# Two CIN layers on one core: products 2,048 wide, layer 0's squares three blocks ahead, x split four blocks at a time

## The diff under test

- A product instruction of VectorE covers all four quarters of the hidden rows (128x2048) instead of two (128x1024). Of the four products of a block, two go to PSUM (`zb`) and two to SBUF (`za`); the low parts stay 1,024 wide, the rounding of `zb` too.
- 12 of the 16 product tiles are split (11 before), 4 stay whole (5 before). GpSimd's two low parts of `za` are both 1,024 wide.
- GpSimd forms the squares three blocks ahead of layer 1 (two before), with `low_a` of layer 1 between a square and its low part. The matmuls of layer 0 stay two blocks ahead.
- The rest of layer 0's products and the split x (`xs`) are formed once for four blocks, two halves side by side on the partitions: 4 loads and 4 copies in 4 KB runs (8 transfers for four blocks), in place of two loads of 2 KB runs in each block. GpSimd's two instructions for it are 1,024 wide, once in four blocks.
- Layer 0's output rows are permuted on the host, so that hidden rows lie on every second partition; each copy into `hid8` reads every eighth partition. The ReLU of layer 0's block b+2 now runs in turn b of ScalarE (it was block b+1's).
- Layer 1's sums are taken by ScalarE in 8 pieces with the ReLU; VectorE's reduction is gone.

The core of the diff:

```diff
-AHEAD = 2
-A_TILES_SPLIT = {2: 2, 3: 1}
...
+GROUP = 4
+XS_RING = 2 * GROUP
...
+SPLIT_TILES = tuple((v, q) for v in (0, 2) for q in range(QUARTERS)) + tuple((v, q) for v in (1, 3) for q in (2, 3))
+WHOLE_TILES = tuple((v, q) for v in (1, 3) for q in (0, 1))
...
+AHEAD, SQ_AHEAD = 2, 3
...
-PE_ORDER = (('X', 0), ('X', 1), ('A', 0), ('A', 1), ('B', 0), ('X', 2), ('B', 1), ('layer0', 0),
-            ('A', 2), ('B', 2), ('X', 3), ('A', 3), ('B', 3))
-PE_ORDER_FIRST = (('layer0 of 1', 0), ('A', 0), ('X', 0), ('B', 0), ('A', 1), ('X', 1), ('B', 1),
-                  ('layer0', 0), ('A', 2), ('X', 2), ('B', 2), ('A', 3), ('X', 3), ('B', 3))
-DVE_ORDER = (('A', 0), ('L', -1), ('B', 0), ('A', 1), ('L', 0), ('B', 1), ('A', 2), ('L', 1),
-             ('B', 2), ('sum1', 0), ('A', 3), ('L', 2), ('B', 3))
-ACT_ORDER = (('B', 0), ('relu0', 0), ('square_high', 0), ('B', 1), ('relu1', 0), ('sum0', 0),
-             ('sum0', 1), ('xz_high', 0), ('sum0', 2), ('A', 2), ('B', 2), ('sum0', 3),
-             ('sum0', 4), ('sum0', 5), ('sum0', 6), ('A', 3), ('B', 3), ('sum0', 7))
-POOL_ORDER = (('square', 0), ('low_a', -1), ('xz', 0), ('square_low', 0), ('xz_low', 0),
-              ('low_a', 2))
-XB_RING, ZB_RING = 4, 1
-Z_RING, B_RING, A_RING, SQ_RING, HID_RING, XZ_RING = 6, 4, 2, 2, 3, 3
+FIRST, BODY, TRIPS = 3, 8, 6
...
-        xz, xzs = sb("xz", [P, C]), sb("xzs", [P, XZ_RING, C], F32R)
...
-        za = sb("za", [P, Z_RING, 2, C])
-        bh, bl = sb("bh", [P, B_RING, 2, C], F32R), sb("bl", [P, B_RING, 2, C], F32R)
...
+        xq, xm = sb("xq", [P, 2, C]), sb("xm", [P, 2, C])
+        xqh, xql = sb("xqh", [P, 2, C], F32R), sb("xql", [P, 2, C], F32R)
+        xs = sb("xs", [P, XS_RING, C], F32R)
...
+        za = sb("za", [P, 2, QUARTERS, C])
+        bh, bl = sb("bh", [P, 2, QUARTERS, C], F32R), sb("bl", [P, 2, QUARTERS, C], F32R)
...
-        hid8 = sb("hid8", [P, HID_RING, QUARTERS, C])
...
+        hid8 = sb("hid8", [P, 2, QUARTERS, C])
...
-        xb = ctx.enter_context(nc.psum_tensor("xb", [P, XB_RING, C], F32))
-        zb = ctx.enter_context(nc.psum_tensor("zb", [P, ZB_RING, 2, C], F32))
...
+        xb = ctx.enter_context(nc.psum_tensor("xb", [P, 2, C], F32))
+        zb = ctx.enter_context(nc.psum_tensor("zb", [P, QUARTERS, C], F32))
...
+                if n >= 2:
+                    if n - 2 < NATIVE0:
+                        sp.wait_ge(s_y0, n - 1)
+                    else:
+                        sp.wait_ge(s_sql, sql_done(n - 2, past))
+                load_x4(n, past)
...
+                    load_rot(n, j, past, s_first_rot_in if n == 0 and j < 2 else s_rot_in[n % 2])
...
+            def load_xq(g, past):
+                if g >= 1:
+                    sp.wait_ge(s_xql, GROUP * g + past)
+                for c in range(2):
+                    cols = bass.ds((GROUP * g + 2 * c) * C + C * past, 2 * C)
+                    rows = bass.AP(x_rows.tensor, x_rows.offset, [[0, 2], [N, F], [1, N]])
+                    sp.dma_start(xq[2 * F * c:2 * F * (c + 1)], rows[:, :, cols]).then_inc(s_xq_in, 16)
+                    sp.dma_start(xm[2 * F * c + F:2 * F * (c + 1)], x_rows[16:16 + F, cols]).then_inc(s_xq_in, 16)
...
+            def copy_xs(g, past):
...
+                if g >= 2:
+                    sp.wait_ge(s_xb, UNITS * (GROUP * g - GROUP) + UNITS * past)
+                for c in range(2):
+                    first = (GROUP * g + 2 * c) % XS_RING
+                    for part, half in ((xqh, c), (xql, 1 - c)):
+                        sp.dma_start(xs[2 * F * half:2 * F * (half + 1), first:first + 2].bitcast(F32),
+                                     part[2 * F * c:2 * F * (c + 1)].bitcast(F32)).then_inc(s_xs_in[first // 2], 16)
+            def copy_y0(n, past):
...
                 sp.wait_ge(s_relu0, n + 1 + past)
...
                 for q in range(QUARTERS):
...
+                    copies = y0r[4 * (q % 2) + 2 * (q // 2):P:G, :].unsqueeze(1).broadcast_to([H, G, C])
+                    sp.dma_start(hid8[:, n % 2, q, :], copies).then_inc(s_hid_in[n % 2], 16)
...
-                n = b + AHEAD
-                if n == 0:
-                    copy_hidden(0, 0)
-                    load(2, 0)
-                    return
-                if n + 2 <= LAST:
-                    load(n + 2, past)
-                if n <= LAST:
-                    copy_hidden(n, past)
-                if n == 1:
-                    put_wr()
+                n, m = b + AHEAD, b + SQ_AHEAD
+                if b % GROUP == 0 and 2 <= b // GROUP + 2 < GROUPS:
+                    load_xq(b // GROUP + 2, past)
+                if b % GROUP == 0 and 1 <= b // GROUP + 1 < GROUPS:
+                    copy_xs(b // GROUP + 1, past)
+                if 0 <= n <= LAST:
+                    copy_y0(n, past)
+                if 2 <= m + 2 <= LAST and b >= -SQ_AHEAD:
+                    load(m + 2, past)
...
+            def rest(g, past):
+                pool.wait_ge(s_xq_in, 64 * (g + 1) + 16 * past)
+                nc.gpsimd.tensor_tensor(xq[:, :, :], xq[:, :, :], xm[:, :, :], ALU.mult).then_inc(s_rest, GROUP)
...
+            def xq_low(g, past):
+                pool.wait_ge(s_xqh, GROUP * (g + 1) + past)
+                nc.gpsimd.tensor_tensor(xql[:, :, :], xq[:, :, :], xqh[:, :, :], ALU.subtract).then_inc(s_xql, GROUP)
...
+            def square(m, past):
...
+            def square_low(m, past):
...
-                        steps[name](n, past)
+                m = b + SQ_AHEAD
+                if b >= 1:
+                    low_a(b - 1, 3, past)
+                if SQUARES_DVE <= m <= LAST:
+                    square(m, past)
+                if b >= 0:
+                    low_a(b, 1, past)
+                if b % GROUP == 2 and 1 <= b // GROUP + 2 < GROUPS:
+                    rest(b // GROUP + 2, past)
+                if b % GROUP == 3 and 1 <= b // GROUP + 2 < GROUPS:
+                    xq_low(b // GROUP + 2, past)
+                if NATIVE0 <= m <= LAST:
+                    square_low(m, past)
...
+            def square_high(m, half, past):
...
+                k = slice(2 * half, 2 * half + 2)
+                nc.scalar.activation(sqh[:, m % 2, k], rot[:, m % 2, k], ACT.Copy).then_inc(s_sqh, 1)
...
             def sum0(n, i, past):
                 act.wait_ge(s_relu0, n + 1 + past)
-                rows = y0r[HID:P, i * D:(i + 1) * D]
-                nc.scalar.activation(rows, rows, ACT.Copy, accum_out=sums0[HID:P, bass.ds(n * SB + i + SB * past, 1)]
+                cols = slice(i * D, (i + 1) * D)
+                nc.scalar.activation(unused[:, cols], y0r[:, cols], ACT.Copy,
+                                     accum_out=sums0[:, bass.ds(n * SB + i + SB * past, 1)]
                                      ).then_inc(s_sum0, 1)
...
+            def sum1(b, i, past):
...
+                act.wait_ge(s_a_used, a_done(b, 3, past))
+                cols = slice(i * D, (i + 1) * D)
+                nc.scalar.activation(y1r[:, cols], y1_of(b)[:, cols], ACT.Relu, bias=bias1[:, :],
+                                     accum_out=sums1[:, bass.ds(b * SB + i + SB * past, 1)]).then_inc(s_sum1, 1)
...
+            def high_b(b, v, half, past):
+                act.wait_ge(s_m, m_done(b, v, past))
...
+                k = slice(2 * half, 2 * half + 2)
+                nc.scalar.activation(bh[:, v // 2, k], zb[:, k], ACT.Copy).then_inc(s_bh, 1)
...
+                n, m = b + AHEAD, b + SQ_AHEAD
+                if b >= 0:
+                    high_b(b, 0, 0, past)
+                    high_b(b, 0, 1, past)
+                    high_a(b, 1, past)
+                if b >= 1:
+                    for i in range(SB):
+                        sum1(b - 1, i, past)
+                if NATIVE0 <= m <= LAST:
+                    square_high(m, 0, past)
+                    square_high(m, 1, past)
+                if b >= 0:
+                    high_b(b, 2, 0, past)
+                    high_b(b, 2, 1, past)
+                    high_a(b, 3, past)
+                if b % GROUP == 2 and 1 <= b // GROUP + 2 < GROUPS:
+                    xq_high(b // GROUP + 2, past)
+                if 0 <= n <= LAST:
+                    relu0(n, past)
+                    if n == 0:
+                        split_w1()
+                    for i in range(SB):
+                        sum0(n, i, past)
...
+            def form(b, v, past):
...
+                    dve.wait_ge(s_hid_in[b % 2], landed(4, b, past))
+                dve.wait_ge(s_xb, m_done(b, v, past))
+                if v % 2 and b >= 1:
+                    dve.wait_ge(s_a_used, a_done(b - 1, v, past))
+                elif v % 2 == 0 and (b, v) != (0, 0):
+                    dve.wait_ge(s_bl, halves_done(b, v - 2, 1, past))
+                to = za[:, v // 2] if v % 2 else zb[:, :]
+                fields = xb[:, v % 2].unsqueeze(1).broadcast_to([P, QUARTERS, C])
+                nc.vector.tensor_tensor(to, fields, hid8[:, b % 2], ALU.mult).then_inc(s_m, 1)
...
```

(220 more changed lines are left out.)

331 lines of the change are left out of this document (79 added, 252 removed).

## The program it belongs to

```python
def _cin(x, weights, biases):              # x: 512 x 32 x 64, weights 128 x 1024 and 128 x 2048
    B, F, D = x.shape
    hidden = x
    finals = []
...
    for i, (w, b) in enumerate(zip(weights, biases)):
        size = w.shape[0]
        z = jnp.einsum('bhd,bfd->bhfd', hidden, x).reshape(B, hidden.shape[1] * F, D)
        y = jnp.einsum('bcd,oc->bod', z, w) + b[None, :, None]
        y = jax.nn.relu(y)
        if i != n_layers - 1:
            hidden, direct = (y[:, :size // 2, :], y[:, size // 2:, :])
        else:
            direct = y
        finals.append(direct)
    return jnp.concatenate(finals, axis=1).sum(-1)
```

## Baseline

| quantity | before |
|---|---|
| time, median of 3 runs | 1180.51 us (1178.62 to 1183.92) |
| profiled execution: its own time, its span | 1179.82 us, 1177.8 us |
| PE busy | 1065.0 us (90%) |
| POOL (GpSimd) busy | 963.4 us (82%) |
| DVE (VectorE) busy | 962.7 us (82%) |
| ACT (ScalarE) busy | 748.0 us (64%) |
| DMA | 162.08 MB, mean 138 GB/s, 52.4% of 16 engines for the main queue |
| chain that ended last | POOL 48%, issue 17%, SPq 15%, DMA 14%, DVE 3% |

### One profiled run, no edit

The page is one execution under the profiler, slowest core; times in us unless marked ns, Lnnn a source line. Parts: engine busy times, 40 slices in busy tenths (PEclk is TensorE's granted clock), DMA queues, the critical chain, the costliest instruction groups (busy, mean ns, idle before and its releaser), DMA issues.

```text
span 1177.8 us, 15148 instructions
## 1 busy us (share of the span) xinstructions
PE 1065.0 (90%) x3843; PEld 731.5 (62%) x3843; DVE 962.7 (82%) x853; ACT 748.0 (64%) x1671; POOL 963.4 (82%) x386
## 2 busy tenths in 40 slices
PE   6479989999898998999999898999998998999998
PEld 2246666666666666666666666666665676666665
DVE  2557898888888888888889789888879888889888
ACT  1255676576676676676576576667667667667664
POOL 1177988888988888988888888888888898898872
PEclk8779999999999999999999999999999999999999
DMA  4454565554554555555565455455455455455542
GB/s 128 124 147 128 150 152 136 145 152 133 142 149 136 138 153 135 140 150 134 139 154 147 129 149 146 134 147 150 131 143 152 131 147 148 131 145 154 132 76 47
DMA packets 87395, 162.08 MB, mean 138 GB/s; under 512 B 7880, under 2 KB 9192, under 8 KB 87208
## 3 DMA queue, kind: packets, MB, share of 16 engines
q1 hardware_dynamic: 86296, 161.02, 52.4%
q10 hardware_dynamic: 1040, 0.51, 0.2%
HBM read 93.96 MB, written 0.39 MB: 80 GB/s over the span
## 4 chain that ended last, share of the span: by engine, by line
POOL 48%; issue 17%; SPq 15%; DMA 14%; DVE 3%; POOLq 1%; PE 0%; ACT 0%; ACTq 0%; DVEq 0%
POOL sql L339 18%; POOL rot L323 11%; DMA x<-x_rows 11%; POOL al L352 10%; SPq L215 8%; POOL xz L334 5%; POOL xzs L346 4%; SPq L254 2%; SPq L223 2%; SPq L219 2%; DMA hid<-y0r 2%; DVE bl L544 1%; DVE za L529 1%; DMA za<-w_far 1%; DMA rot<-x_rows 1%
## 5 line engine op out<-in xcount | busy, mean ns | idle before, releaser
L438 ACT ACTIVATE bh<-zb 128x1024 fp32r<-128x1024 f32 x256 | 261.4, 1021 | 368.9 <-DVE zb L538 365.5
L529 DVE TENSOR_TENSOR za<-xb,hid 128x1024 f32<-128x1024 f32 x256 | 311.3, 1216 | 151.8 <-DMA hid<-y0r 151.8
L339 POOL TENSOR_TENSOR sql<-rot,sqh 128x2048 fp32r<-128x2048 f32 x61 | 279.6, 4584 | 104.0 <-ACT sqh L393 104.0
L538 DVE TENSOR_TENSOR zb<-xb,hid 128x1024 f32<-128x1024 f32 x256 | 315.5, 1232 | 14.5 <-DVE bl L544 2.2
L544 DVE TENSOR_TENSOR bl<-zb,bh 128x1024 fp32r<-128x1024 f32 x256 | 312.7, 1221 | 14.7 <-ACT bh L438 13.9
L323 POOL TENSOR_TENSOR rot<-x,rot 128x2048 f32<-128x2048 f32 x62 | 285.7, 4608 | 35.8 <-DMA x<-x_rows 35.3
L649 PE MATMUL y<-za,w1n 128*128 128x512 f32 x640 | 300.6, 600 | 0.0
L352 POOL TENSOR_TENSOR al<-za,ah 128x1024 fp32r<-128x1024 f32 (+1 forms) x128 | 236.2, 1845 | 29.4 <-ACT ah L431 20.3
L629 PE MATMUL y<-bh,w1h 128*128 128x512 f32 x512 | 228.6, 447 | 0.0
L629 PE MATMUL y<-bh,w1l 128*128 128x512 f32 x512 | 203.9, 398 | 0.0
L649 PEld LDWEIGHTS y<-za,w1n 128*128 128x128 f32 x640 | 124.0, 194 | 106.8 <-issue 91.9
(11 more groups left out here) (48 smaller groups left out, 1133.1 us busy)
## 6 DMA issues: line engine op xcount, KB each, us to landing
rot<-x_rows SPq DMA_DIRECT2D x256, 256.0 KB
hid<-y0r SPq DMA_DIRECT2D x256, 256.0 KB, 7.0
x<-x_rows SPq DMA_DIRECT2D x64, 256.0 KB
rot<-x_rows SPq DMA_DIRECT2D x128, 64.0 KB, 8.2
za<-w_tiles SPq DMA_DIRECT2D x1, 1024.0 KB, 8.6
za<-w_near ACTq DMA_DIRECT2D x1, 256.0 KB, 3.0
out<-sums SPq DMA_DIRECT2D x1, 256.0 KB, 2.0
za<-w_far ACTq DMA_DIRECT2D x1, 192.0 KB, 4.2
```

Of the source, the lines that this page charges most:

```text
L339: done(nc.gpsimd.tensor_tensor(sql[:, n % SQ_RING], rot[:, n % 2], sqh[:, n % SQ_RING], ALU.subtract), s_square_low, splits0_done(n, past))
L438: nc.scalar.activation(bh[:, unit(b, v) % B_RING], zb_of(b, v), ACT.Copy).then_inc(s_b_high, 1)
L529: nc.vector.tensor_tensor(za[:, u % Z_RING], fields, hid8[:, b % HID_RING, 0:2, :], ALU.mult).then_inc(s_a, 1)
L538: nc.vector.tensor_tensor(zb_of(b, v), fields, hid8[:, b % HID_RING, 2:4, :], ALU.mult).then_inc(s_b, 1)
```

## Forecast, written ahead of the run

GpSimd's loop was taken to bound the kernel before at 17.4 us a block; after, TensorE at 15.6 and GpSimd at up to 16.4 gave 16.15: 64 x (17.4 - 16.15) = 80 us less, 1100 us (1050 to 1165).

## On the chip

The edit cost 26.3% of the run time.

| quantity | before | after |
|---|---|---|
| time, median | 1181.36 us (4 runs) | 1491.26 us (1491.1 to 1493.2, 4 runs) |
| ratio of after to before | | 1.2628, 95% interval 1.2596 to 1.2659: slower |
| span of the profiled execution | 1177.8 us | 1489.4 us |
| a block in the steady part | 17.4 us (23 squares in 400 us) | 22.2 us (18 squares in 400 us) |
| VectorE busy | 962.7 us | 883.4 us |

What follows compares the result with a forecast made beforehand.

Steps and rivals of the forecast that it cites:

- GpSimd's loop bounds the kernel before: Kernel before: GpSimd's square (4.61 us), its low part (4.58) and smaller products follow one another, 17.4 us a block.
- a wait for ScalarE's rounding: GpSimd's loop before: 1.7 us a block waiting for rounded squares, to be covered by a low part of layer 1.
- VectorE's wait for the hidden copies: Kernel before: 2.4 us a block, to be covered by moving the ReLU ahead of the copies nearly a block earlier.
- The sum of the forecast: Per block after: GpSimd 15.2 us, VectorE under 14.7, TensorE 15.6, SyncE's issuing 14.3; 16.15 taken.
- SyncE's issuing: SyncE's queue after: 11 transfers a block at 1.3 us each, 14.3 us, close behind TensorE.
- The strongest way to the other side: Every fourth turn, eight extra transfers (10 us of issue) delay copies and loads: 1180 to 1260 us; slower given 0.11.
- 16.15 us a block: Block time taken for the changed kernel, against 17.4 before: 80 us less over 64 blocks, 1100 us.
- TensorE's 15.6: TensorE as the new limit: 53 fp32r matmuls and four whole tiles of two matmuls, 15.6 us a block.
- GpSimd's 16.4: GpSimd's need after the change in blocks where the four-block products fall: 16.4 us.

## Looking back

### Why the prediction was wrong

The forecast was 1100 us (1050 to 1165) with 0.84 for faster; measured were 1491.26 us, 1.26 times the 1181.36 us before.

**The main cause.** The time is set by DMA transfers that use only a few of the 16 DMA engines, by the shape of their access pattern. The five loads of x and its rotations in each block have, before and after, an outermost dimension of 4 and run at 97 GB/s with a DMA share of 0.26 to 0.29, about four engines. They alone need 5 x 0.262 MB / 97 GB/s = 13.5 us a block. The change adds two loads for four blocks with an outermost dimension of 2, at 48 GB/s and a share of 0.13, about two engines. When every load of x in the changed kernel was given an outermost dimension of 16 or 32, with bytes and instructions alike but for two more transfers in each group of four blocks (and other rows of x read by the five loads), it took 1086.65 us instead of 1491.26.

**The step that failed: "GpSimd's loop bounds the kernel before".** GpSimd's own work was 15.3 us of each 17.4 us block (351.7 us busy in 400), and the rest was read as a wait for ScalarE's rounding (1.7 us a block) and VectorE's wait for the hidden copies (2.4 us), to be hidden by a better order. With nothing but the shape of its loads changed to 16, the kernel before fell from 1182.77 to 1046.46 us, and GpSimd's wait for ScalarE from 39.6 us to 1.9 us in 400 us. VectorE's wait fell from 54.8 us to 0.0. These waits were late data seen from the engines' side. In the changed kernel the wait for ScalarE was gone, though with its loads over 16 engines 17.1 us of it came back. What held it up were the loads: GpSimd waited 134.5 us in 400 for them, and VectorE still 53.4 us for the hidden copies. The sum of the forecast has no term at all for the time of the transfers themselves.

**The second misreading: the issue time.** What the forecast did count of DMA was SyncE's issuing: all 11 transfers of a block at 1.3 us, the pace of the hidden copies before, 14.3 us a block. That pace is not a price for all: in the kernel before with its loads on 16 engines the hidden copies kept it (5.04 us for four), but four rotated loads were issued in 2.76 us, against 5.2 to 5.9 us without that. So about half of the issue time of these loads was the full queue pushing back. SyncE's queue before waited for GpSimd only 22.9 us in 700, so it was nearly always behind, which was a sign that DMA was the limit; a DMA share of 52.4% over 16 engines hid it, since four busy engines count as a quarter.

**The strongest way to the other side** was named at the right spot, the eight extra transfers for four blocks, but as 10 us of issue ahead of the copies and loads, which came to 1260 us at worst. With ten transfers in place of eight, the two-engine loads among them replaced by loads of 32 rows, the kernel took 1409.94 us, 81 us less: not the issues, but the engines that the loads occupy. One such two-engine load in every second block, added to the kernel before, took it from 1182.77 to 1329.65 us, 4.7 us each; the same bytes with an outermost dimension of 16 to only 1227.37 us.

**How the new block adds up.** An estimate from the stretches, as if transfers ran one after another: loads of x 13.5 us; hidden copies 1.05 MB at 215 GB/s, 4.9; the two-engine loads 0.52 MB for four blocks at 48 GB/s, 2.7; the other six new transfers, 1.31 MB for four blocks at 215 GB/s, 1.5. Together 22.6 us, measured 22.2. The same sum for before, with 0.13 MB in place of the last two, gives 19.0 us against 17.4 measured, so before some of it overlapped. That overlap was lost is read from this sum and was not isolated: issuing the loads ahead of the hidden copies made the kernel with 32-row loads slower, 1464.29 instead of 1409.94 us. By the same sum that kernel, with all its added 1.83 MB for four blocks at 215 GB/s, needs 20.5 us a block, where about 21 were measured (38 low parts of squares in 800 us). So by this estimate the added bytes are 1.5 of the 3.6 us a block, 227 us in all, between that kernel and the one before; what makes the other 2 us is open.

**What was right.** The durations of the compute engines, and nearly their sum: 16.15 us a block and 1100 us were forecast, and with the loads spread over 16 engines the changed kernel took 1086.65 us. That it comes so close is in part luck, since 16.15 was picked between TensorE's 15.6 and GpSimd's 16.4 without working. And the kernel before, treated alike, took 1046.46 us (one run each): without the limit of DMA the change is no gain either. TensorE holds 86% and 94% of the two chains, and was busy for 388.7 and for 400.0 of 400 us. An estimate from the starts before (0.23 us for an fp32r matmul, 0.43 for one of a whole tile) gives TensorE 50 x 0.23 + 10 x 0.43 = 15.8 us a block before and 53 x 0.23 + 8 x 0.43 = 15.6 after, so behind the loads there was 0.2 us a block to win. Why the changed kernel is slower instead was not tested; in it GpSimd, busy for 368.2 of 400 us, waits 31.8 us for ScalarE.

### What to carry to other kernels

Before a chain of engines is believed, look at DMA in stretches of a few microseconds: a share that rested at 0.26 or 0.13 with a fixed rate meant transfers confined to four or two engines here, and the mean over 16 hid a full queue. Read the outermost dimension of every access pattern, a leading broadcast above all; 16 in front took 11.5% off the time of the kernel before here. A wait of one compute engine for another may only hand on late data, and an issue time that varies, here from 0.6 us to several, may be back-pressure and not cost. The Trainium skill, page "DMA: Bandwidth & Descriptors", section "Rules for kernel authors", names such a leading broadcast as a case that confines a transfer; these runs agree and put the price of one 256 KB load at 4.7 us with a dimension of 2 and 1.5 us with 16.

### What the runs showed of the hardware

The engines of a two-engine load are among those that the four-engine loads already fill. Otherwise an added load would have found idle engines, of which the stretches at 97 GB/s leave about 12 of 16, and not cost 4.7 us. The trace of the kernel before with such a load added shows it: while the load runs beside the others (first line) the share is 0.26, as without it (second line). Counted from the packets, 1.2 of the 4 KB that only the added load has and 2.9 of 2 KB move at a time in the first stretch, and 4.2 of 2 KB in the second.

```profile
632.00:640.00 8.00, 8.00 (x34) 5.97 (x33) 4.88 (x5) 2.44 (x5) 7.70 (x4) 1.00 0.26 85
641.00:645.00 4.00, 4.00 (x12) 1.99 (x11) 3.93 (x5) 3.91 (x8) 2.64 (x1) 1.00 0.26 98
```

Late data also cost TensorE its clock: in one wait it did nothing from 848 to 856 us, the granted clock fell within that time to 0.50 of full speed (1.2 of 2.4 GHz), stayed there while the first matmuls ran again, and rose between 860 and 864 us. Windows of the kernel after; behind the stretch and its length stands PE's busy time; the last three columns are the granted clock, the DMA share and GB/s:

```profile
844.00:848.00 4.00, 3.31 (x12) 1.80 (x10) 0.00 (x0) 0.00 (x0) 2.84 (x2) 1.00 0.21 82
848.00:852.00 4.00, 0.00 (x0) 0.00 (x0) 0.00 (x0) 0.00 (x0) 0.00 (x0) 0.87 0.24 77
852.00:856.00 4.00, 0.00 (x0) 0.00 (x0) 1.51 (x1) 1.47 (x8) 0.00 (x0) 0.50 0.26 89
856.00:860.00 4.00, 2.50 (x5) 1.74 (x6) 4.00 (x3) 4.00 (x15) 0.00 (x0) 0.50 0.40 133
860.00:864.00 4.00, 4.00 (x13) 2.53 (x13) 3.78 (x4) 2.45 (x17) 0.00 (x0) 0.85 0.88 228
```

The mean granted clock was 0.97 before and 0.874 after. With the loads over 16 engines it was 0.995 in the kernel before and 0.975 in the changed one: in these runs the clock followed the loads.
